# Expert gates by repeating DMA reads instead of spreading matmuls, and expert steps as four 64 by 64 tiles

**Profile.** One profiled execution on the slowest core, in us unless ns is written; L12 is line 12 of the kernel. 1 busy time (PEld: TensorE's weight loads), 2 busy tenths in 40 slices (PEclk: granted clock), 3 DMA queues, 4 the chain that ended last, 5 costly groups with the idle time before them and its releaser, 6 DMA issues.

```text
span 1472.0 us, 18607 instructions
## 1 busy us (share of the span) xinstructions
PE 1299.4 (88%) x5834; PEld 597.0 (41%) x5834; DVE 1178.3 (80%) x2620; ACT 584.1 (40%) x1118; POOL 686.7 (47%) x673
## 2 busy tenths in 40 slices
PE   2687999999999999999999999999999999885044
PEld 1333344444444444444444444444444444332023
DVE  2467788888888888888889988888888988762984
ACT  1333344444444444444444444444443454422210
POOL 1334454455455555455445545545554454332154
PEclk9899999999999999999999999999999999998557
DMA  1000112222221222222211122222212211114500
GB/s 50 15 18 17 29 43 54 58 58 58 58 58 47 54 58 58 58 58 58 58 46 47 40 56 58 58 58 58 51 50 58 58 44 43 43 45 103 116 24 15
DMA packets 208768, 74.90 MB, mean 51 GB/s; under 512 B 138493, under 2 KB 208189, under 8 KB 208669
## 3 DMA queue, kind: packets, MB, share of 16 engines
q1 hardware_dynamic: 207389, 72.10, 19.8%
q0 software_dynamic: 1024, 1.57, 0.3%
q10 hardware_dynamic: 256, 0.03, 0.0%
HBM read 22.84 MB, written 50.86 MB: 50 GB/s over the span
## 4 chain that ended last, share of the span: by engine, by line
PE 29%; issue 28%; POOL 27%; DVE 12%; ACT 3%; SPq 1%; POOLq 0%; DMA 0%; DVEq 0%; ACTq 0%
PE banks L1142 11%; PE banks L1239 8%; POOL hat_tiles L429 7%; PE banks L1116 4%; POOL hat_tiles L421 4%; POOL hat L421 4%; POOL hat L429 4%; DVE z_half L776 3%; PE banks L1228 3%; POOL gate_part L452 2%; ACT pair_tiles L559 2%; POOL gate_part L458 2%; POOL gate_part L461 1%; POOL ln_mean L413 1%; POOL rl L454 1%
## 5 line engine op out<-in xcount | busy, mean ns | idle before, releaser
L1142 PE MATMUL banks<-pair_tiles,conv_w 128*128 128x512 f32 x1260 | 618.2, 599 | 9.4 <-DVE pair_tiles L763 8.0
L776 DVE TENSOR_TENSOR z_half<-banks,pair_tiles 128x512 f32<-128x512 f32 x512 | 328.1, 683 | 80.4 <-PE banks L1228 80.2
L1142 PEld LDWEIGHTS banks<-pair_tiles,conv_w 128*128 128x128 f32 x1260 | 219.2, 192 | 184.6 <-issue 146.8
L1239 PE MATMUL banks<-z_half,expert_pair_w 128*64 128x512 f32 x1024 | 251.3, 610 | 2.1 <-DVE z_half L776 2.1
L429 POOL TENSOR_TENSOR hat<-hat,ln_rstd 128x1024 f32<-128x1024 f32 x64 | 121.7, 1902 | 213.2 <-DVE ln_rstd L744 213.2
L413 POOL TENSOR_TENSOR ln_mean<-ln_sum,one_over_c 128x16 f32<-128x16 f32 x128 | 28.3, 221 | 341.0 <-DVE ln_sum L723 341.0
L731 DVE TENSOR_REDUCE ln_var<-square 128x16 f32<-128x1024 f32 x128 | 155.2, 1213 | 19.4 <-ACT square L532 19.2
L1228 PE MATMUL banks<-gate_c,spread 128*128 128x512 bf16 x512 | 158.1, 386 | 11.5 <-DVE z_half L776 11.2
L559 ACT ACTIVATE pair_tiles<-banks 64x512 f32<-64x512 f32 x256 | 151.5, 592 | 23.4 <-PE banks L1116 14.8
L429 POOL TENSOR_TENSOR hat_tiles<-hat_tiles,ln_rstd 128x1024 f32<-128x1024 f32 x64 | 121.6, 1901 | 12.1 <-DVE ln_rstd L744 12.1
L537 ACT ACTIVATE ln_dev<-ln_var,eps 128x16 f32<-128x16 f32 x128 | 39.4, 308 | 216.2 <-DVE ln_var L731 215.4
(11 more groups left out here) (186 smaller groups left out, 1516.6 us busy)
## 6 DMA issues: line engine op xcount, KB each, us to landing
pair_tiles<-in_x SPq DMA_DIRECT2D x32, 512.0 KB, 5.1
out_x<-x_t SPq DMA_DIRECT2D x32, 512.0 KB, 3.3
kept_rows<-x_t SPq DMA_DIRECT2D x64, 256.0 KB, 4.8
kept_rows<-hat SPq DMA_DIRECT2D x64, 256.0 KB, 3.5
pair_tiles<-in_L_ffn_weight SPq DMA_DIRECT2D x1, 2080.0 KB
conv_w<-in_L_conv_W SPq DMA_DIRECT2D x4, 80.0 KB, 2.4
bias_rest<-in_L_ffn_expert_b ACTq DMA_DIRECT2D x16, 2.0 KB
conv_w<-in_L_conv_W SPq DMA_DIRECT2D x4, 64.0 KB, 2.5
```

The source lines that it names most:

```text
L776: nc.vector.tensor_tensor(z_half[(2 * k + p) % Z_BUFS][:, :], g_ps[p], halves(dup_c[n][p], k // EPAIRS), ALU.mult).then_inc(s_z, 1)
L1142: last = mm(conv_ps[l][:, :, lo:hi], conv_w[l][:, tap, :], src[:, :, lo + d:hi + d], start=(i == 0), stop=(i == len(SHIFTS) - 1))
L1239: mm(ffn_ps[hb][C * p:C * p + C, :], expert_pair_w[:, a, :], z_half[(2 * k + p) % Z_BUFS][:, :], start=False, stop=(a == EPAIRS - 1), skip ...
```

**Timings so far.**

- time, median of 3 (lowest to highest): 1473.86 us (1473.46 to 1476.65)
- the profiled execution: its time, span: 1473.69 us, 1472.0 us
- TensorE matmul busy: 1299.4 us (88%)
- VectorE busy: 1178.3 us (80%)
- ScalarE busy: 584.1 us (40%)
- GpSimd busy: 686.7 us (47%)
- moved by DMA: 74.90 MB, mean 51 GB/s
- all DMA of the hardware queue, share of 16 engines: 19.8%
- granted TensorE clock, mean: 0.953

**Computes.**

```python
x = x + conv_scan(ln_c(x), conv0_W)    # row by row: new = row + relu(conv1d(previous new, W)), 9 taps
t = tokens(x)
t = t + L0_ffn(ln_t(t))                # the layer that the change acts on
x = x + conv_scan(ln_c(x), conv1_W)
t = t + L1_ffn(ln_t(t))                # 32 experts that choose 8 tokens each; in the tail

def L0_ffn(x):                         # 8 experts of 64 x 64, 65,536 tokens, each takes two
    router_probs = softmax(x @ router_w + router_b)
    top_p, top_i = top_k(router_probs, 2)
    top_p = top_p / sum(top_p)
    expert_out = einsum('bnd,edc->bnec', x, expert_w) + expert_b
    return einsum('bnk,bnkc->bnc', top_p, take(expert_out, top_i))
```

**Change tried.** The gates stay f32. GpSimd writes one tile `gate_tok` (one add instead of five steps), one transpose and one evacuation turn it, and SyncE stores it to device memory (`gate_mem`, 64 KB a pair). For each expert one DMA then reads the gates of the 2,048 tokens, the same 4 KB into 64 partitions at a time, into one entry of a ring of seven tiles (512 KB each); a ninth, small entry holds the gates of all experts for the bias. The normalised rows are evacuated once (`hat1_c`) and copied to two PSUM banks, and VectorE multiplies these banks with a ring entry, in place, in one operation of 128 x 1024 per expert. The expert step is four matmuls of 64 x 64 weights on 512 tokens each, at four tile positions. The router has two column tiles instead of four. The ring entries are issued by SyncE in between its loads and stores, in the order below, and the orders of TensorE and ScalarE change slightly. The set-up loses the bf16 constants.

```diff
+        ring = [pair_tile(11 + n) for n in range(3)] + [sb(f"gates{n}", [P, B, P]) for n in range(RING - 3)]
         y_c = [row_tile(14 + l) for l in range(2)]
         ffn_c = pair_tile(16)
...
 
         banks = ctx.enter_context(nc.psum_tensor("banks", [P, 8, HALF], F32))
         conv_ps = [banks[:, n, :].rearrange("p (b j) -> p b j", b=B) for n in range(2)]
-        g_ps = [banks[:, 2 + n, :] for n in range(2)]
+        hat1_ps = banks[:, 2:4, :].rearrange("p a n -> p (a n)")
         ffn_ps = [banks[:, 4 + n, :] for n in range(2)]
...
             sp.dma_start(b2_rows[:, :], weight2[:, HID, :]).then_inc(dma_sem["w_gate"], 16)
+
+            def ring_entry(m, t, par):
+
+                q, n = t - L_EXPERT, (par - L_EXPERT) % 2
+                if not runs(q):
+                    return
+                j = ENTRIES * q + m
+                tile, rows = ring[j % RING], gate_mem[n].rearrange("(e f b) s -> e f (b s)", e=N_E, f=2)
+                wait(sp, s_ex, j - RING + 1)
+                for f in range(2):
+                    if m == 0:
+                        sp.dma_start(tile[C * f:C * f + N_E, :, :].rearrange("p b s -> p (b s)"), rows[:, f, :]
+                                     ).then_inc(s_ring[j % RING], 16)
+                if m:
+                    sp.dma_start(tile[:, :, :].rearrange("p b s -> p (b s)"),
+                                 rows[m - 1].unsqueeze(1).to_broadcast([2, C, PAIR_COLS])
+                                 ).then_inc(s_ring[j % RING], 16)
+
             def iteration(t, par):
+                q, n = t - L_GATE, (par - L_GATE) % 2
+                if runs(q):
+                    sp.wait_ge(s_gate_c, q + 1)
+                    wait(sp, s_ex, ENTRIES * (q - 1))
+                    sp.dma_start(gate_mem[n], gate_c[:, :]).then_inc(s_gate_mem, 16)
+                    sp.wait_ge(s_gate_mem, 16 * (q + 1))
+                for m in range(4):
+                    ring_entry(m, t, par)
+                q, n = t, par
+                if runs(q) and not (isinstance(q, int) and q == 0):
+                    wait(sp, s_x1, 2 * (q - 1))
+                    sp.dma_start(x_t[n][:, :, :], x_pairs[q]).then_inc(s_x_loaded[n], 16)
                 q, n = t - L_X3, (par - L_X3) % 2
                 if runs(q):
                     sp.wait_ge(s_x3, 2 * (q + 1))
@@ -360,15 +393,15 @@
                     for p in range(2):
                         sp.dma_start(kept_pairs[q][:, :, p, 0:C], x3_t[n][:, :, C * p:C * p + C]
                                      ).then_inc(s_kept_x[n], 16)
-                q, n = t, par
-                if runs(q) and not (isinstance(q, int) and q == 0):
-                    wait(sp, s_x1, 2 * (q - 1))
-                    sp.dma_start(x_t[n][:, :, :], x_pairs[q]).then_inc(s_x_loaded[n], 16)
+                for m in range(4, 7):
+                    ring_entry(m, t, par)
                 q = t - L_LOGIT
                 if runs(q):
                     sp.wait_ge(s_hat[3], q + 1)
                     for p in range(2):
                         sp.dma_start(kept_pairs[q][:, :, p, C:ROW], hat3[:, p::2, :]).then_inc(s_kept_hat, 16)
+                for m in range(7, ENTRIES):
+                    ring_entry(m, t, par)
 
             all_iterations(iteration)
...
                 if not runs(q):
                     return
                 first, second, gate, rest = rl[2], rl[5], rl[6], rl[7]
-                by_batch = lambda ap: ap.rearrange("p (b f) e -> p b (f e)", f=2)
-                steps = 6
+                steps = 2
                 gp.wait_ge(s_share, q + 1)
                 gp.tensor_tensor(gate[:, :, :], first[:, :, :], spread_over(rs[7][:, :], N_E), ALU.mult
                                  ).then_inc(s_gp, 1)
                 gp.tensor_tensor(rest[:, :, :], second[:, :, :], spread_over(rs[8][:, :], N_E), ALU.mult
                                  ).then_inc(s_gp, 1)
                 gp.wait_ge(s_gp, steps * q + 2)
-                wait(gp, s_gate_ptr, 2 * q)
-                copies = [gate_part[:, :, n::PARTS, :] for n in range(PARTS)]
-
-                def for_copies(n, ap):
-                    return by_batch(ap[:, :, :]).unsqueeze(2).to_broadcast(copies[n].shape)
-
-                gp.tensor_tensor(copies[0], for_copies(0, gate), for_copies(0, rest), ALU.add).then_inc(s_gp, 1)
-                gp.wait_ge(s_gp, steps * q + 3)
-                gp.tensor_tensor(gate[:, :, :], gate[:, :, :], rest[:, :, :], ALU.add).then_inc(s_gp, 1)
-                gp.wait_ge(s_gp, steps * q + 4)
-                gp.tensor_tensor(by_batch(rest[:, :, :]), by_batch(gate[:, :, :]), gate_part[:, :, 0, :],
-                                 ALU.subtract).then_inc(s_gp, 1)
-                gp.tensor_tensor(copies[1], for_copies(1, gate),
-                                 gate_part[:, :, 0:1, :].to_broadcast(copies[1].shape), ALU.subtract).then_inc(s_gp, 1)
-                gp.wait_ge(s_gp, steps * q + 6)
-                gp.tensor_tensor(copies[2], for_copies(2, rest), gate_part[:, :, 1:2, :].to_broadcast(copies[2].shape),
-                                 ALU.subtract).then_inc(s_gate_part, 1)
+                wait(gp, s_gate_ptr, q)
+                by_expert = lambda ap: ap[:, :, :].rearrange("p (b f) e -> p e f b", f=2)
+                gp.tensor_tensor(gate_tok[:, :, :, :], by_expert(gate), by_expert(rest), ALU.add
+                                 ).then_inc(s_gate_tok, 1)
 
...
+            def hat1_evac(hb, t, par):
+
+                q = t - L_ROUTE
+                if not runs(q):
+                    return
+                wait(act, s_route_mm, q)
+                wait(act, s_hat1_ps, 2 * q)
                 act.wait_ge(s_dup_tr, 2 * q + hb + 1)
-                for p in range(2):
-                    for copy in range(2):
-                        nc.scalar.activation(halves(dup_c[n][p][C * copy:C * copy + C, :, :], hb),
-                                             turn_ps[hb][C * p:C * p + C, :], ACT.Copy).then_inc(s_dup_c, 1)
+                nc.scalar.activation(halves(hat1_c, hb), turn_ps[hb], ACT.Copy).then_inc(s_dup_c, 1)
+
+            def hat1_to_psum(t, par):
+
+                q = t - L_EXPERT
+                if not runs(q):
+                    return
...
-                for hb in range(2):
-                    act.wait_ge(s_ex, 2 * G_STEPS * q + G_STEPS * (hb + 1))
-                    nc.scalar.activation(halves(ffn_c, hb), ffn_ps[hb], ACT.Copy).then_inc(s_ffn_c, 1)
+                act.wait_ge(s_ex, ENTRIES * (q + 1))
+                for f in range(2):
+                    nc.scalar.activation(halves(ffn_c, f), ffn_ps[f], ACT.Copy).then_inc(s_ffn_c, 1)
 
             def gate_evac(t, par):
-                q, n = t - L_GATE, (par - L_GATE) % 2
-                if not runs(q):
-                    return
-                free_again(act, s_g, 2 * G_STEPS, q)
-                for hb in range(2):
-                    act.wait_ge(s_gate_ptr, 2 * q + hb + 1)
-                    nc.scalar.activation(gate_c[n][:, HALF * hb:HALF * hb + HALF],
-                                         turn_ps[hb].bitcast(BF16)[:, 0:HALF], ACT.Copy
-                                         ).then_inc(s_gate_c, 1)
+                q = t - L_GATE
+                if not runs(q):
+                    return
+                wait(act, s_gate_mem, 16 * q)
+                act.wait_ge(s_gate_ptr, q + 1)
+                nc.scalar.activation(gate_c[:, :], turn_ps[0][:, 0:P], ACT.Copy).then_inc(s_gate_c, 1)
 
             def early_sums(t):
...
             def scaled(k, t, par):
 
-                q, n = t - L_EXPERT, (par - L_EXPERT) % 2
-                if not runs(q):
-                    return
-                for p in range(2):
-                    step = 2 * G_STEPS * q + 2 * k + p
-                    dve.wait_ge(s_g, step + 1)
-                    wait(dve, s_ex, step - (Z_BUFS - 1))
-                    nc.vector.tensor_tensor(z_half[(2 * k + p) % Z_BUFS][:, :], g_ps[p], halves(dup_c[n][p], k // EPAIRS),
-                                            ALU.mult).then_inc(s_z, 1)
+                q = t - L_EXPERT
+                if not runs(q):
+                    return
+                j = ENTRIES * q + 1 + k
+                dve.wait_ge(s_hat1_ps, 2 * (q + 1))
+                dve.wait_ge(s_ring[j % RING], 16 * ring_loads(j))
+                z = ring[j % RING][:, :, :].rearrange("p b s -> p (b s)")
+                nc.vector.tensor_tensor(z, hat1_ps, z, ALU.mult).then_inc(s_z, 1)
 
             def add_turned(hb, s_tr, q, new, old, s_new):
                 dve.wait_ge(s_tr, 2 * q + hb + 1)
...
@@ -853,14 +851,19 @@
                 if not runs(q):
                     return
                 free_again(dve, s_centred[2], 1, q)
-                for hb in range(2):
-                    add_turned(hb, s_ffn_tr, q, x2_t[n], x1_t[n], s_x2)
+                wait(dve, s_x3, 2 * (q - 1))
+                for f in range(2):
```

(137 more changed lines are left out.)

40 lines of the change are left out of this document (16 added, 24 removed).

**Outcome.** Run time went up by 144.2%.

The kernel takes 3603.49 us (3598.18 to 3604.91, four runs) against 1475.26 us before: 2.442 times as long, 95% interval 2.438 to 2.446. The profiled execution has a span of 3602.2 us. The forecast was 1500 us with a range of 1400 to 1560.

A forecast was written before the change was run, and what follows sets the result against it. TensorE was taken to bind before, VectorE close behind; late gates would lift an iteration from about 35 us to 39 to 40, against 38.9 before. Over 32 pairs that is plus 0 to 50 us: 1500 us, range 1400 to 1560.

The forecast's parts named there:

- late gates: Expert gates now come by DMA on a shared queue; waits for experts 6 and 7 and expert 0 lengthen the iteration.
- The sum behind it: Per iteration: about 35 us without either wait, 39 to 40 with both; over 32 pairs plus 0 to 50 us.
- two stalls of 2.3 and 1.2 us: VectorE waits about 2.3 us for gates of experts 6 and 7, about 1.2 us for expert 0's.
- 512 KB lands in 3.3 us: Gate read for experts 6 and 7: takes the 3.3 us that 512 KB took to land, plus the stores ahead.
- Reads behind the stores: Gates of experts 6 and 7, issued behind the store of the normalised rows, stall VectorE about 2.3 us.
- Late gates at the start of an iteration: Gates of expert 0 arrive near 733.8 us, about 1.2 us later than VectorE could go.
- TensorE's gain: Sixteen bf16 spreading matmuls leave TensorE, about 3.5 us an iteration once overlap is left out; it then needs about 35 us.
- four 64 by 64 tiles run side by side: Expert steps on TensorE: four tiles expected to run together, as the router's four tiles did, eight passes in 1.07 us.
- VectorE would work about 33.8 us an iteration: VectorE multiplies the same elements in half as many operations: about 33.8 us an iteration, against 34.4 before.
- TensorE's 35 us of work: After the spreading matmuls leave, TensorE needs about 35 us an iteration.
- about 35 us without either wait: VectorE's order gives an iteration of about 35 us if neither gate wait occurs, against about 38.9 us before.

**Why the prediction was wrong.**

**The kernel got slower as forecast, but far more so, and the forecast direction did not follow from the sum.** The forecast was 1500 us for a reason, late gates, that is the right one in kind; the kernel takes 3603 us. The sum behind it does not close: an iteration of about 35 us and two stalls of 2.3 and 1.2 us make 38.5 us, less than the 38.9 us before, and not the 39 to 40 that the prediction went on with. By its own terms the kernel would have been some 13 us faster, so that it got slower is partly luck.

**The main cause: each large gate read was carried by two of the sixteen DMA engines.** In a stretch with gate reads alone the DMA share is 0.13 at 52 GB/s, 26 GB/s for each of two engines, and entries of 512 KB come 10.1 us apart. Eight an iteration make 81 us, where the whole iteration had taken 38.8 us; VectorE waited 2173 us for them. The source of the read leads with a dimension of 2, the two halves of a pair's tokens. With the same bytes read by two DMAs whose sources lead with the 64 repeats, the share rises to 1.01 in a burst, and the kernel takes 1749.1 us instead of 3603.5. With the leading 2 kept and 128 different rows read instead of two repeated ones, it takes 3630.1 us, so the repetition is not the cause.

**The step that failed: "512 KB lands in 3.3 us".** The prediction took the landing time of a gate read from the store of `out_x`, of the same size. That store leads with 128 partitions; the gate read leads with 2, and one is done only every 10.1 us. A landing time belongs to a shape as well as to a size. The prediction also summed two single waits an iteration and never asked what eight reads cost together: even on all engines, where gate reads alone ran at 228 GB/s, 4 MB are 18 us of an iteration of 39.

**Reads behind the stores: right in kind, too small.** The forecast named a stall of about 2.3 us for the gates of experts 6 and 7, whose reads are issued behind the stores of the normalised rows. Once all DMA engines worked, issuing these two reads ahead of those stores took the kernel from 1749.1 to 1539.0 us, 6.4 us an iteration. The wait for the gates of expert 6 had been 5.5 us on average, and it went to zero. A second place of the same kind was not in the prediction: the read for expert 3 is the first behind the stores of the rows, and VectorE waited 3.7 us for it, and still 3.3 us with the two other reads moved. In the kernel as changed both stalls are drowned by the main cause.

**Late gates at the start of an iteration.** The forecast was 1.2 us for expert 0. With each read made as two that lead with 64, it was 0.25 us on average, over the 26 iterations looked at. VectorE also came there later, though: it had waited about 3 us for TensorE's transposes of the last convolution layer, which stand behind the gate transpose. All waits for gates together were 301 us in that kernel, 9.4 us for each of 32 pairs, and 124 us, 3.9 us a pair, with the reads for experts 6 and 7 issued early (1539.0 us).

**TensorE's gain: right in its terms, never returned in time.** That four 64 by 64 tiles run side by side was right: the eight passes of an expert step took 1.09 us at the full clock. That VectorE would work about 33.8 us an iteration was close: 342 us in 400 us at a period of 39.7 are 33.9. TensorE's 35 us of work was close as well: with seven eighths of the gate data left out it was busy 368 of 400 us, 36.5 us an iteration, at a granted clock of 0.97; taken to the full clock that is about 35.4 us, an estimate from these two numbers. But an iteration of "about 35 us without either wait" was wrong: there, with 6.5 us of waits for gates left in the whole kernel, it still took 39.7 us, against 38.8 before. TensorE waited in each for rows to be normalised (2.2 us) and for the evacuation of the gates (1.0 us), where before the change it had waited 0.2 us in 400, and VectorE for transposes (2.3 us). The prediction divided the work by engine and took the orders as free of waits on one another. Moving the gate transpose behind the transposes of the rows took 12 us off the median (1506.1 against 1518.1 us) and the wait for the evacuation away, but put others in its place, so what binds there stays open.

**The clock.** The granted clock of TensorE was 1.00 in the steady part before and has a mean of 0.70 after: it idled more than half of the time there (463 us busy in 1000 us). An expert step that took 1.09 us at a granted clock of 1.00 (2.4 GHz) took 1.98 us at 0.50 (1.2 GHz), after TensorE had stood idle for 9.1 us. That the lower clock adds little while TensorE itself waits for gates is likely but was not tested; in the kernel with an eighth of the gate data, where TensorE's work and waits fill the iteration, the 0.97 is worth about 1.1 us an iteration (3% of 36.5 us, an estimate).

**What to carry to other kernels.**

Before a DMA pattern goes on a critical path, look at the outermost dimension of both of its sides: a leading 2 left two engines here, and splitting it into two DMAs that lead with 64 gave this kernel 1854 us back. A low DMA share with VectorE waiting for DMA is not spare bandwidth; compute share times sixteen first, and if it is a small whole number in a stretch with one kind of DMA, as the 2 was here, suspect the shape. A landing time read from one DMA holds for its shape and its place in the queue, not for its size alone. And work taken off the busiest engine did not come back as time here, as other waits and a lower clock took its place.

**What the runs showed that was not expected.**

- Two engines moved 26 GB/s each; with all sixteen in use the same packets of 4 KB went at 228 GB/s in a stretch with gate reads alone, 14 GB/s each, with a share of 1.04. Eight times the engines gave 4.4 times the rate.
- In a burst the issue itself becomes slow: two stores of 256 KB took SyncE 5.85 us to issue, where they had taken 1.96 us before the change; in the kernel as changed one issue took up to 10.8 us, and 512 KB loads of x landed after 26.4 us instead of 5.1 us, though they lead with 128 themselves. They share a queue with the slow reads.
